# A graph network's one-pass attention layers: the next chunk's table look-ups move into the softmax's gaps, and the chunks at both ends of a layer get 16 tiles

## The chip, the cores and the metric

The kernel runs on one core of one Trainium2 chip. The metric is the time of one execution on the device in microseconds (us). Engines are named as in the profile: PE is TensorE (PEld its weight loads), DVE is VectorE, ACT is ScalarE, POOL is GpSimd, SP is SyncE.

## The reference, cut to what matters

Four graph blocks follow each other on 3125 nodes with 256 features and 53125 given edges; 3125 self-loops are appended. The changed code computes the attention of the second block and the three attention layers of the fourth. All four have 4 heads and this core:

```python
e = jax.nn.leaky_relu(al_s[src] + al_d[dst], 0.2)
emax = jax.ops.segment_max(e, dst, num_segments=num_nodes)
ee = jnp.exp(e - emax[dst])
denom = jax.ops.segment_sum(ee, dst, num_segments=num_nodes)
alpha = ee / (denom[dst] + 1e-16)
out = jax.ops.segment_sum(alpha[:, :, None] * h[src], dst, num_segments=num_nodes)
```

So each edge needs a score from its source and its target node, a softmax over all edges with the same target, and a weighted sum of the source rows by target.

## The kernel before, in words

A prologue (about half of the time) sorts the edges by target and runs the other blocks. Then each of the four one-pass layers goes once over the sorted edges. An edge tile is 128 edges, there are T = 440 tiles; a group is KF = 4 tiles, a pair is 2 tiles, and a chunk is CH = 24 tiles, that is 6 groups or 12 pairs. Before, a layer has NC = 19 chunks: 18 of 24 tiles and a last one of 8.

Per tile or group the work is this. POOL gathers the source rows of a tile, with their source terms, from DRAM by an indirect DMA (`fused_pool`, L1851) into a ring of 64 tiles. SP loads per group the edges' target numbers, broadcast to all partitions (`loc_rows`, L1877, two buffers), and four windows of the table of target terms (`dst_table`, L1883, five buffers); per chunk it loads eight blocks of run flags (L1867, L1871). ACT makes two one-hot matrices: `turn(g)` (L1909, L1910) for the look-up, into three buffers, and `choose(g)` (L1898, L1901) for the sum. PE does `look(c, g)` (L1942: one-hot times window, which gives each edge its target term) and `produce(q)` (L1958: source rows times the chosen one-hot, eight recorded matmuls of 128 columns for a pair, into one of four product banks). DVE does `score` (L2024, L2030: sum and leaky ReLU of a whole chunk), `soften` (the softmax, which runs back and forth between DVE, PE and ACT), `weigh(c, g)` (L2038: rows times attention) and `add(q)` (L2050: a pair's products into the sums).

Each engine runs its own list in program order, and semaphores join them. In `soften` DVE asks PE for transposes and small products and ACT for three exponentials (L1922 to L1924); while it waits it does the late pairs 6 to 11 and the late groups 4 and 5 of the chunk before (PE's products of these stand between the transposes). After it, DVE weighs groups 0 to 3 and adds pairs 0 to 5 of the present chunk, and then comes the next chunk's `score`, which needs all of that chunk's look-ups.

What sets the order of the look-ups: on ACT, the turns and two chooses of a chunk stand before its own exponentials, behind the last four chooses of the chunk before. On PE the look-ups of chunk c stand between pairs of chunk c-1: after pairs 0-1, 2-3, 4-5 and 6-7 one group each, and the last two groups after that. `turn(g)` waits until `look(g-3)` is done, SP's `loc_rows` for group g until `turn(g-2)` is done, and a window of group g until `look(g-5)` is done.

Of the kernel before, what the change touches and what calls it, by code (L numbers as in the profile page):

```python
# [49 lines left out]
KF = 4  # L50
# [1745 lines left out]
def by_head(row):  # L1796
    return row.rearrange("p (h c) -> p h c", h=H1)
# [16 lines left out]

CHUNKS = [(t, min(CH, T - t)) for t in range(0, T, CH)]
NC, NG, NQ = len(CHUNKS), T // KF, T // 2
# [9 lines left out]
def answered(layer, c, what):  # L1826

    return TOTALS_IN * (NC * layer + c) + what


def groups_of(c):
    t, n = CHUNKS[c]
    return range(t // KF, (t + n) // KF)


def pairs_of(c):
    t, n = CHUNKS[c]
    return range(t // 2, (t + n) // 2)


def fused_pool(m, pool, layer, tables):

    f = m.fz
    m.n.sync.wait(pool, tables)
    for g in range(NG):
        if g >= JD:
            pool.wait_ge(f.on_product, NQ * layer + 2 * (g - JD) + 2)
        if g >= JF:
            pool.wait_ge(f.on_scored, NC * layer + (g - JF) * KF // CH + 1)
# [37 lines left out]
def fused_scalar(m, act, step, layer):  # L1887

    f, a = m.fz, m.ag

    def choose(g):

        if g >= JF:
            act.wait_ge(f.on_product, NQ * layer + 2 * (g - JF) + 2)
        at = g % JF * KF
        for k in range(KF):
            t = g * KF + k
            last = act.activation(m.sel[:, at + k, :], a.iota, ACT.Abs, scale=-1.0, bias=a.loc[:, t:t + 1])  # L1898
# [12 lines left out]

    if not layer:
        a.begun.receive(act)
    f.begun.receive(act)
    for c in range(NC):
        groups = groups_of(c)
        for i, g in enumerate(groups):
            turn(g)
            if i < 2:
                choose(g)  # L1920
        act.wait_ge(f.on_shifted, NC * layer + c + 1)
        act.activation(f.first, f.shift, ACT.Exp)  # L1922
        act.activation(f.grown, f.shift, ACT.Exp)
        act.activation(f.shrunk, f.gap, ACT.Exp).then_inc(f.on_grown, 1)  # L1924
        for g in groups[2:]:
            choose(g)


def fused_tensor(m, pe, layer):
# [5 lines left out]
    def look(c, g):  # L1935

        if c:
            pe.wait_ge(f.on_scored, NC * layer + c)
        pe.wait_ge(f.on_turned, NG * layer + g + 1)
        pe.wait_ge(f.window_in[g % J], f.window0 + 16 * KF * (NG // J * layer + g // J + 1))  # L1940
        for k in range(KF):
            last = pe.matmul(f.reached[:, g * KF + k - CHUNKS[c][0], :], f.turned[:, g % 3, k, :],  # L1942
                             f.window[:, g % J, k, :], start=True, stop=True)
        last.then_inc(f.on_ald, 1)
# [31 lines left out]

    f.begun.receive(pe)
    for c in range(NC):
        old = list(pairs_of(c - 1)) if c else []
        groups = list(groups_of(c))  # L1980
        for i, g in enumerate(groups):
            for q in old[2 * i:2 * i + 2] if i < 4 else []:
                produce(q)
            look(c, g)
        for q in old[2 * len(groups):8]:
            produce(q)
        pe.wait_ge(f.on_scored, NC * layer + c + 1)
# [17 lines left out]
        out.then_inc(f.on_answered, 1)  # L2005
    for q in pairs_of(NC - 1):
        produce(q)


def fused_vector(m, dve, step, layer, slope, least, guard):  # L2010
# [50 lines left out]
    def soften(c, old, first):  # L2061
# [3 lines left out]
        through = f.through[:, b]  # L2065
        carried = by_head(f.on_row)[:, :, 0]
        chained, sums_chained = f.chained[b], f.sums_chained[b]
        before, sum_before = (by_head(x[1 - b][:, RF:2 * RF])[:, :, CH] for x in (f.chained, f.sums_chained))
        ops = (ALU.add, ALU.max)
        if old:  # L2070
            pairs, groups = list(pairs_of(c - 1)), list(groups_of(c - 1))

# [5 lines left out]
        dve.tensor_copy(f.ends, f.second[:, 0:P:P - 1]).then_inc(f.on_asked, 1)  # L2078
        if old:
            add(pairs[6], first)  # L2080

# [4 lines left out]
        step.mark(dve.tensor_scalar(f.gap, f.gap, 0.0, None, ALU.min))  # L2086
        if old:
            weigh(c - 1, groups[4])
            add(pairs[7], first)

# [3 lines left out]
        dve.tensor_tensor(f.shift, f.x, f.most, ALU.subtract).then_inc(f.on_shifted, 1)  # L2094
        if old:
            weigh(c - 1, groups[5])
            add(pairs[8], first)

# [4 lines left out]
        step.mark(dve.tensor_tensor(f.brought, sum_before, f.shrunk, ALU.mult))  # L2103
        if old:
            add(pairs[9], first)

# [9 lines left out]
                                    f.one_over.unsqueeze(2).to_broadcast(wide), ALU.mult))  # L2116
        if old:
            add(pairs[10], first)

        dve.wait_ge(f.on_answered, answered(layer, c, SUM_COLS_IN))  # L2120
        step(dve.scalar_tensor_tensor(f.second, led1, f.sum_cols[:, 1:2], f.first, ALU.mult, ALU.add))
        dve.scalar_tensor_tensor(f.total, leads1, f.sum_cols[:, 0:1], f.second, ALU.mult, ALU.add).then_inc(f.on_asked, 1)
        if old:
            add(pairs[11], first)
        t, n = CHUNKS[c]
        first = nodes(t, t + min(n, CH // 2))

# [3 lines left out]
        step(dve.tensor_tensor(f.attention[:, b].rearrange("p h t -> p (h t)"), f.grown_back, f.inverse, ALU.mult))  # L2131
        return first

# [9 lines left out]
    for c, (t, n) in enumerate(CHUNKS):  # L2143
# [463 lines left out]
```

## Time and profile before

| | us |
|---|---|
| median of 3 runs | 5880.7 (5878.96 to 5890.51) |
| the profiled execution's own time | 5873.99 |
| its span in the trace | 5872.2 |
| PE busy | 3581.8 (61%) |
| DVE busy | 3585.3 (61%) |
| ACT busy | 2313.5 (39%) |
| POOL busy | 3134.4 (53%) |

The busy times are of the whole execution and join stages with different limits, so they don't name the bound; the four one-pass layers have to be read by themselves. The mean granted PE clock is 0.711 of full speed.

### The profile page before, as it was taken

Reading aid. Unit: us, or ns where it says so; the run is one execution under the profiler, and the core shown is the slowest. Engines: PE = TensorE matmul, PEld = TensorE weight load, DVE = VectorE, ACT = ScalarE, POOL = GpSimd, SP = SyncE. Lnnn points to the kernel's source line nnn. Section 1 sums busy time; section 2 is a strip of 40 time slices with the busy share of each in tenths; the row PEclk is TensorE's granted clock in tenths of the full one; section 3 lists DMA queues with packets and bytes.
Section 4 is the critical chain, followed back from the end, with each engine's and each line's share of the span. In section 5 each row is a group of like instructions: output and inputs, shape, how many; then the busy total and the mean of one; then the engine's idle time right before and its main releaser. Section 6 shows DMA issues by size and latency. Waiting matters only on the chain.

```text
span 5872.2 us, 81750 instructions
## 1 busy us (share of the span) xinstructions
PE 3581.8 (61%) x20528; PEld 3247.2 (55%) x20528; DVE 3585.3 (61%) x8199; ACT 2313.5 (39%) x5490; POOL 3134.4 (53%) x3142
## 2 busy tenths in 40 slices
PE   5888834555235555931766726577765667656766
PEld 3788823444235544721666625466664666646666
DVE  3865525666784445144677756477774777657776
ACT  3011104333233332442555521455544555445555
POOL 0277756777737773002766400476634766257662
PEclk9555557788667777975777757677776777767777
DMA  3233337666313332005655420355534555255552
GB/s 104 73 95 87 89 16 210 193 197 198 90 33 92 93 92 65 0 6 120 143 127 129 98 44 1 104 139 131 127 81 115 140 128 131 64 132 138 128 129 70
DMA packets 716753, 609.76 MB, mean 104 GB/s; under 512 B 471000, under 2 KB 611659, under 8 KB 715568
## 3 DMA queue, kind: packets, MB, share of 16 engines
q0 software_dynamic: 140800, 357.94, 22.4%
q1 hardware_dynamic: 575649, 248.42, 18.1%
q8 instruction: 111, 1.82, 0.1%
q14 instruction: 193, 1.58, 0.1%
HBM read 563.62 MB, written 42.34 MB: 103 GB/s over the span
## 4 chain that ended last, share of the span: by engine, by line
PE 28%; POOL 24%; DVE 15%; issue 14%; ACT 14%; DMA 3%; SPq 1%; DVEq 1%; ACTq 0%; POOLq 0%; PEldq 0%
POOL sb_rows L522 15%; PE bank_low L1958 9%; POOL sorted_edges L487 7%; ACT sb_sel L1898 7%; PE bank_high L1942 6%; ACT sb_sel L1901 3%; DVE sb_sums L2050 3%; PE bank_low L1242 2%; PE bank_high L1958 2%; PE bank_high L1513 1%; POOL sb_rows L1851 1%; DVE sb_sums L875 1%; PE bank_low L1524 1%; PE bank_low L1027 1%; PE bank_high L1242 1%
## 5 line engine op out<-in xcount | busy, mean ns | idle before, releaser
L1851 POOL DMA_INDIRECT sb_rows<-row_table,sb_src_i x1120 | 1059.5, 946 | 1557.8 <-DMA dst_table<-sb_w 1102.0
L1851 POOL DMA_INDIRECT sb_h<-row_table,sb_src_i x640 | 605.5, 946 | 275.6 <-issue 182.6
L1958 PE MATMUL bank_low<-sb_sel,sb_rows 128*128 128x128 f32 x3360 | 610.9, 352 | 198.4 <-ACT sb_sel L1901 148.2
L2050 DVE TENSOR_TENSOR sb_sums<-sb_sums,bank_low 128x256 f32 x1320 | 554.4, 420 | 228.7 <-PE bank_low L1958 118.1
L1958 PEld LDWEIGHTS bank_low<-sb_sel,sb_rows 128*128 128x128 f32 x3360 | 564.5, 260 | 203.5 <-ACT sb_sel L1901 150.5
L522 POOL DMA_INDIRECT sb_rows<-v_table,sb_src_i x440 | 512.6, 1165 | 235.3 <-issue 131.0
L1942 PE MATMUL bank_high<-sb_sums 128*128 128x4 f32 x3520 | 465.1, 261 | 246.5 <-DMA sb_sums<-dst_table 217.8
L1942 PEld LDWEIGHTS bank_high<-sb_sums 128*128 128x128 f32 x3520 | 475.3, 214 | 249.6 <-issue 231.0
L522 POOL DMA_INDIRECT sb_rows<-k_table,sb_src_i x440 | 493.6, 1122 | 193.9 <-issue 134.0
L1898 ACT ACTIVATE sb_sel<-sb_w 128x128 f32<-128x128 f32 x1760 | 555.0, 385 | 0.0
L487 POOL DMA_INDIRECT sorted_edges<-sb_sums x440 | 447.3, 1017 | 126.4 <-issue 117.2
L1909 ACT ACTIVATE sb_sums<-sb_sums,sb_cols 128x512 f32<-128x512 bf16 x440 | 314.5, 715 | 470.3 <-DMA sb_sums<-loc_rows 289.4
L1958 PE MATMUL bank_low<-sb_sel,sb_h 128*128 128x128 f32 x1920 | 354.5, 356 | 118.1 <-ACT sb_sel L1901 84.2
L1958 PEld LDWEIGHTS bank_low<-sb_sel,sb_h 128*128 128x128 f32 x1920 | 329.0, 264 | 121.2 <-ACT sb_sel L1901 85.5
L1922 ACT ACTIVATE bank_high<-sb_sums 100x128 f32<-100x128 f32 x76 | 21.4, 281 | 817.0 <-DVE sb_sums L2094 817.0
L2038 DVE TENSOR_TENSOR sb_rows<-sb_rows,bank_low 128x1024 f32<-128x1024 f32 x280 | 332.1, 1212 | 2.1 <-DVE sb_sums L2150 0.5
L1027 PE MATMUL bank_low<-sb_sums,sb_rows 128*128 128x128 f32 x1056 | 194.8, 367 | 164.7 <-DVE sb_sums L983 164.4
L1910 ACT ACTIVATE sb_sums<-sb_sums 128x512 f32<-128x512 f32 x440 | 277.6, 631 | 14.0
L1901 ACT ACTIVATE sb_sel<-sb_sel 128x512 f32<-128x512 f32 x440 | 277.1, 630 | 13.9
L1027 PEld LDWEIGHTS bank_low<-sb_sums,sb_rows 128*128 128x128 f32 x1056 | 187.2, 278 | 172.3 <-DVE sb_sums L983 172.3
L679 PE MATMUL bank_low<-sb_sums,sb_w 128*128 128x256 f32 x220 | 99.9, 600 | 277.3 <-DVE sb_rows L707 273.7
L701 DVE TENSOR_TENSOR sb_rows<-sb_rows,sb_sums 128x2048 f32<-128x2048 f32 x55 | 126.2, 2294 | 222.0 <-DMA sb_rows<-k_table,sb_src_i 222.0
(391 smaller groups left out, 7668.7 us busy)
## 6 DMA issues: line engine op xcount, KB each, us to landing
sb_sums<-q_table SPq DMA_DIRECT2D x440, 128.0 KB
sb_sums<-loc_rows SPq DMA_DIRECT2D x440, 128.0 KB
sb_rows<-in_dst_row SPq DMA_DIRECT2D x55, 512.0 KB, 3.8
sb_sums<-dst_table SPq DMA_DIRECT2D x1760, 2.0 KB
sb_edge<-run_flags SPq DMA_DIRECT2D x288, 84.0 KB
sb_rows<-row_table,sb_src_i POOLq DMA_INDIRECT x1120
sb_rows<-in_efT SPq DMA_DIRECT2D x55, 260.0 KB
row_table<-sb_h SPq DMA_DIRECT2D x4, 2843.8 KB
```

The costliest lines, as they stand in the source:

```text
L487: pool.indirect_dma_start(out=m.sorted[:, :], out_offset=bass.IndirectOffsetOnAxis(ap=s.pos_now[:, j, k:k + 1], axis=0), in_=s.payload[:, ...
L522: pool.indirect_dma_start(out=m.rows[:, j * K + k, 0:width], out_offset=None, in_=table[:, :], in_offset=bass.IndirectOffsetOnAxis(ap=m.sr ...
L1027: last = pe.matmul(m.banks[b][:, (2 * i + f) * P:(2 * i + f + 1) * P], m.rows[:, j * K + k, f * P:(f + 1) * P], a.sel[j][:, k, :], start=T ...
L1851: pool.indirect_dma_start(out=ring_rows(m, t, 1)[:, 0, :], out_offset=None, in_=m.row_table[:, :], in_offset=bass.IndirectOffsetOnAxis(ap= ...
L1898: last = act.activation(m.sel[:, at + k, :], a.iota, ACT.Abs, scale=-1.0, bias=a.loc[:, t:t + 1])
L1901: act.activation(sel, sel, ACT.Relu, scale=-1.0, bias=1.0).then_inc(f.on_chosen, 1)
L1909: step(act.activation(out, f.loc_row[:, g % 2, :], ACT.Abs, scale=-1.0, bias=m.n.cols[:, 16:17]))
L1910: act.activation(out, out, ACT.Relu, scale=-1.0, bias=1.0).then_inc(f.on_turned, 1)
L1942: last = pe.matmul(f.reached[:, g * KF + k - CHUNKS[c][0], :], f.turned[:, g % 3, k, :], f.window[:, g % J, k, :], start=True, stop=True)
L1958: last = pe.matmul(f.products[q % 4][:, (2 * i + half) * P:(2 * i + half + 1) * P], row[:, half * P:(half + 1) * P], m.sel[:, t % RING, :] ...
L2038: dve.tensor_tensor(rows, rows, edges.unsqueeze(3).to_broadcast([P, KF, H1, D // H1]), ALU.mult).then_inc(f.on_weighed, 1)
L2050: dve.tensor_tensor(w, w, bank, ALU.add).then_inc(f.on_added, 1)
```

## The change

The list of chunks becomes 16 tiles, 17 times 24 tiles, and 16 tiles; there are still 19. On ACT the turns of the next chunk's groups 0 to 2 come before this chunk's exponentials, and those of groups 3 to 5, with two chooses, after this chunk's late chooses. On PE the next chunk's look-ups 0 to 2 come right after the last softmax products, ahead of pair 0; look-ups 3, 4 and 5 come after pairs 1, 3 and 5, and pairs 6 and 7 after them. A wait of `look` for the score of the chunk before is dropped, as the transposes ahead of it already wait for that. DVE's order stays, with rules for short chunks. No instruction of a kind is added or removed but for those that go with the chunks' sizes.

```diff
-CHUNKS = [(t, min(CH, T - t)) for t in range(0, T, CH)]
+ENDING = (T % CH + CH) // 2
+CHUNKS = [(0, ENDING)] + [(t, CH) for t in range(ENDING, T - ENDING, CH)] + [(T - ENDING, ENDING)]
...
+def chunk_of(g):
+    return sum(g * KF >= t for t, _ in CHUNKS) - 1
...
         if g >= JF:
-            pool.wait_ge(f.on_scored, NC * layer + (g - JF) * KF // CH + 1)
+            pool.wait_ge(f.on_scored, NC * layer + chunk_of(g - JF) + 1)
...
+    for g in groups_of(0):
+        turn(g)
+    for g in groups_of(0)[:2]:
+        choose(g)
     for c in range(NC):
-        groups = groups_of(c)
-        for i, g in enumerate(groups):
+        ahead = groups_of(c + 1) if c + 1 < NC else []
+        for g in ahead[:3]:
             turn(g)
-            if i < 2:
-                choose(g)
         act.wait_ge(f.on_shifted, NC * layer + c + 1)
...
-        for g in groups[2:]:
+        for g in groups_of(c)[2:]:
+            choose(g)
+        for g in ahead[3:]:
+            turn(g)
+        for g in ahead[:2]:
             choose(g)
...
-        if c:
-            pe.wait_ge(f.on_scored, NC * layer + c)
         pe.wait_ge(f.on_turned, NG * layer + g + 1)
...
+    for g in groups_of(0):
+        look(0, g)
     for c in range(NC):
         old = list(pairs_of(c - 1)) if c else []
-        groups = list(groups_of(c))
-        for i, g in enumerate(groups):
-            for q in old[2 * i:2 * i + 2] if i < 4 else []:
-                produce(q)
-            look(c, g)
-        for q in old[2 * len(groups):8]:
-            produce(q)
...
-    for q in pairs_of(NC - 1):
-        produce(q)
+        ahead = list(groups_of(c + 1)) if c + 1 < NC else []
+        for g in ahead[:3]:
+            look(c + 1, g)
+        for i, q in enumerate(pairs_of(c)[:8]):
+            produce(q)
+            if i % 2:
+                for g in ahead[3 + i // 2:4 + i // 2]:
+                    look(c + 1, g)
```

PE, from the last softmax products of a middle chunk on, before (L2002 and L2004 are these products, L1958 is a pair's, L1942 a look-up's):

```order
L2002 MATMUL bank_high<-sb_consts,sb_sums 128x100 [waits fused_softmax_asked]
L2004 MATMUL bank_high<-sb_consts,sb_sums 128x1 x2
L1958 MATMUL bank_low<-sb_sel,sb_rows 128x128 [waits fused_added,fused_weighed,fused_chosen]
L1958 MATMUL bank_low<-sb_sel,sb_rows 128x128 x3
L1958 MATMUL bank_low<-sb_sel,sb_rows 128x128 [waits fused_added]
L1958 MATMUL bank_low<-sb_sel,sb_rows 128x128 x3
L1942 MATMUL bank_high<-sb_sums 128x4 [waits windows_in4,fused_turned,fused_scored]
L1942 MATMUL bank_high<-sb_sums 128x4 x3
```

The same place of the change (the lines are now L2007, L2009, L1968 and L1952):

```order
L2007 MATMUL bank_high<-sb_consts,sb_sums 128x100 [waits fused_softmax_asked]
L2009 MATMUL bank_high<-sb_consts,sb_sums 128x1 x2
L1952 MATMUL bank_high<-sb_sums 128x4 [waits windows_in2,fused_turned]
L1952 MATMUL bank_high<-sb_sums 128x4 x3
L1952 MATMUL bank_high<-sb_sums 128x4 [waits windows_in3,fused_turned]
L1952 MATMUL bank_high<-sb_sums 128x4 x3
L1952 MATMUL bank_high<-sb_sums 128x4 [waits windows_in4,fused_turned]
L1952 MATMUL bank_high<-sb_sums 128x4 x3
L1968 MATMUL bank_low<-sb_sel,sb_rows 128x128 [waits fused_added,fused_weighed,fused_chosen]
L1968 MATMUL bank_low<-sb_sel,sb_rows 128x128 x3
```

Three look-ups now stand between the softmax's last products and the first pair, where before the first pair followed at once. At the other end of the same stretch, PE of the change just ahead of the next chunk's softmax (L1993 is its first transpose):

```order
L1952 MATMUL bank_high<-sb_sums 128x4 [waits windows_in2,fused_turned]
L1952 MATMUL bank_high<-sb_sums 128x4 x3
L1968 MATMUL bank_low<-sb_sel,sb_rows 128x128 [waits fused_added,fused_weighed,fused_chosen]
L1968 MATMUL bank_low<-sb_sel,sb_rows 128x128 x3
L1968 MATMUL bank_high<-sb_sel,sb_rows 128x128 [waits fused_added]
L1968 MATMUL bank_high<-sb_sel,sb_rows 128x128 x3
L1993 MATMUL bank_high<-sb_consts,sb_sums 100x128 [waits fused_scored]
```

The last look-up now has two pairs between it and the transpose, where before the last three look-ups stood directly ahead of it. ACT of the change, around the exponentials of a middle chunk (L1930; a turn is L1915 and L1916, a choose L1904 and L1907):

```order
L1904 ACTIVATE sb_sel<-sb_w 128x128 x3
L1907 ACTIVATE sb_sel<-sb_sel 128x512 [waits scalar_step]
L1915 ACTIVATE sb_sums<-sb_sums,sb_cols 128x512 [waits rows_of_edges_in0,fused_ald]
L1916 ACTIVATE sb_sums<-sb_sums 128x512 [waits scalar_step]
L1915 ACTIVATE sb_sums<-sb_sums,sb_cols 128x512 [waits rows_of_edges_in1,fused_ald]
L1916 ACTIVATE sb_sums<-sb_sums 128x512 [waits scalar_step]
L1915 ACTIVATE sb_sums<-sb_sums,sb_cols 128x512 [waits rows_of_edges_in0,fused_ald]
L1916 ACTIVATE sb_sums<-sb_sums 128x512 [waits scalar_step]
L1930 ACTIVATE bank_high<-sb_sums 100x128 [waits fused_shifted]
```

These three turns belong to the chunk after the one whose exponentials follow; before, six turns of the chunk's own groups stood here, two of them with a choose behind them.

## Rows read from the trace of the kernel before

**Rows 1.** Waits, whole execution: waiter, releaser, us in total, times, longest.

```profile
DVE sb_sums L2024 <- PE bank_high L1942: 266.3, 64, 6.1
POOL sb_rows L1851 <- DVE sb_sums L2030: 126.0, 34, 7.2
```

**Rows 2.** Timeline, a middle chunk of layer 0: start, duration, engine, line.

```profile
2849.14 0.60 PE L2004 MATMUL bank_high<-sb_consts,sb_sums 1*128 1x1 f32 x4
2851.94 3.48 DVE L2038 TENSOR_TENSOR sb_h<-sb_h,bank_low 128x1024 f32<-128x1024 f32 x3
2853.26 3.75 PE L1958 MATMUL bank_low<-sb_sel,sb_h 128*128 128x128 f32 x16 [3.51 <-ACT sb_sel L1901]
...
2864.91 3.05 PE L1942 MATMUL bank_high<-sb_sums 128*128 128x4 f32 x24
2868.09 0.26 DVE L2024 TENSOR_TENSOR sb_sums<-sb_rows,bank_high 128x96 f32<-128x96 f32 x1 [4.31 <-issue]
...
2875.43 0.28 ACT L1922 ACTIVATE bank_high<-sb_sums 100x128 f32<-100x128 f32 x1 [9.95 <-DVE sb_sums L2094]
...
2885.76 3.48 DVE L2038 TENSOR_TENSOR sb_rows<-sb_rows,bank_low 128x1024 f32<-128x1024 f32 x3
```

**Rows 3.** Windows: stretch, length, busy us of each engine, granted clock (PEclk), DMA.

```profile
2856.95:2867.15 10.20, 10.20 (x94) 10.20 (x93) 5.25 (x11) 4.12 (x7) 7.75 (x9) 1.00 0.77 171
2867.20:2868.70 1.50, 0.76 (x5) 0.67 (x4) 0.57 (x2) 0.00 (x0) 1.18 (x2) 0.50 0.55 174
2988.80:2996.80 8.00, 8.00 (x37) 8.00 (x38) 5.47 (x9) 5.03 (x10) 6.16 (x7) 0.50 0.66 155
2744.80:2761.90 17.10, 11.09 (x48) 10.68 (x48) 0.00 (x0) 11.05 (x20) 12.84 (x14) 0.50 0.74 168
2834.00:2868.00 34.00, 23.82 (x165) 22.36 (x165) 24.59 (x61) 19.18 (x45) 25.74 (x28) 0.79 0.60 139
```

**Rows 4.** The chain that ended last: two pairs and a look-up.

```profile
2894.48 1.89 PE bank_low L1958 x16
2896.37 0.79 PE bank_high L1942 x8
```

**Rows 5.** Timeline, PE, another chunk: two pairs, a look-up, the next pair.

```profile
2988.78 3.75 PE L1958 MATMUL bank_low<-sb_sel,sb_rows 128*128 128x128 f32 x16 [3.50 <-ACT sb_sel L1901]
...
2992.33 1.71 PE L1942 MATMUL bank_high<-sb_sums 128*128 128x4 f32 x8
...
2993.90 0.56 PE L1958 MATMUL bank_low<-sb_sel,sb_rows 128*128 128x128 f32 x1
```

**Rows 6.** Timeline, start of layer 0.

```profile
2733.85 0.94 POOL L1851 DMA_INDIRECT sb_rows<-row_table,sb_src_i  x1 [459.32 <-DMA dst_table<-sb_w]
...
2749.06 0.42 SPq L1877 DMA_DIRECT2D sb_sums<-loc_rows  x1
...
2753.00 0.72 ACT L1909 ACTIVATE sb_sums<-sb_sums,sb_cols 128x512 f32<-128x512 bf16 x1 [1.86 <-DMA sb_sums<-loc_rows]
...
2755.34 1.84 PE L1942 MATMUL bank_high<-sb_sums 128*128 128x4 f32 x8 [2.29 <-DMA sb_sums<-dst_table]
...
2766.30 0.26 DVE L2024 TENSOR_TENSOR sb_sums<-sb_rows,bank_high 128x96 f32<-128x96 f32 x1 [23.92 <-DMA sb_rows<-row_table,sb_src_i]
...
2771.95 0.28 ACT L1922 ACTIVATE bank_high<-sb_sums 100x128 f32<-100x128 f32 x1 [10.68 <-DVE sb_sums L2094]
...
2779.70 1.22 DVE L2038 TENSOR_TENSOR sb_rows<-sb_rows,bank_low 128x1024 f32<-128x1024 f32 x1
...
2797.95 0.22 DVE L2024 TENSOR_TENSOR sb_sums<-sb_rows,bank_high 128x64 f32<-128x64 f32 x1 [6.12 <-PE bank_high L1942]
```

**Rows 7.** Timeline, end of layer 0: last chunk's score, weighs and last add.

```profile
3376.17 0.19 DVE L2024 TENSOR_TENSOR sb_sums<-sb_h,bank_high 128x32 f32<-128x32 f32 x1 [0.59 <-issue]
...
3393.28 2.35 DVE L2038 TENSOR_TENSOR sb_h<-sb_h,bank_low 128x1024 f32<-128x1024 f32 x2
...
3401.23 0.97 DVE L2050 TENSOR_TENSOR sb_sums<-sb_sums,bank_high 128x256 f32 x2 [0.20 <-DVE sb_sums L2050]
```

More of the change, by code:

```diff
@@ L1812, in first_nodes @@
     return first
-CHUNKS = [(t, min(CH, T - t)) for t in range(0, T, CH)]
+ENDING = (T % CH + CH) // 2
+CHUNKS = [(0, ENDING)] + [(t, CH) for t in range(ENDING, T - ENDING, CH)] + [(T - ENDING, ENDING)]
+assert ENDING % KF == 0 and ENDING >= 4 * KF and CHUNKS[-2][0] + CH == T - ENDING
 NC, NG, NQ = len(CHUNKS), T // KF, T // 2
@@ L2066, in soften, with weigh_late, add_late @@
         carried = by_head(f.on_row)[:, :, 0]
+        filled = CHUNKS[c - 1][1] if c else CH
         chained, sums_chained = f.chained[b], f.sums_chained[b]
-        before, sum_before = (by_head(x[1 - b][:, RF:2 * RF])[:, :, CH] for x in (f.chained, f.sums_chained))
+        before, sum_before = (by_head(x[1 - b][:, RF:2 * RF])[:, :, filled] for x in (f.chained, f.sums_chained))
         ops = (ALU.add, ALU.max)
-        if old:
-            pairs, groups = list(pairs_of(c - 1)), list(groups_of(c - 1))
+        pairs, groups = (list(pairs_of(c - 1)), list(groups_of(c - 1))) if old else ([], [])
+        def weigh_late(i):
+            for g in groups[i:i + 1]:
+                weigh(c - 1, g)
+        def add_late(i):
+            for q in pairs[i:i + 1]:
+                add(q, first)
         dve.wait_ge(f.on_answered, answered(layer, c, X_IN))
@@ L2078, in soften @@
         dve.tensor_copy(f.ends, f.second[:, 0:P:P - 1]).then_inc(f.on_asked, 1)
-        if old:
-            add(pairs[6], first)
+        add_late(6)
         dve.wait_ge(f.on_answered, answered(layer, c, ROWS_IN))
@@ L2086, in soften @@
         step.mark(dve.tensor_scalar(f.gap, f.gap, 0.0, None, ALU.min))
-        if old:
-            weigh(c - 1, groups[4])
-            add(pairs[7], first)
+        weigh_late(4)
+        add_late(7)
         dve.wait_ge(f.on_answered, answered(layer, c, COLS_IN))
@@ L2094, in soften @@
         dve.tensor_tensor(f.shift, f.x, f.most, ALU.subtract).then_inc(f.on_shifted, 1)
-        if old:
-            weigh(c - 1, groups[5])
-            add(pairs[8], first)
+        weigh_late(5)
+        add_late(8)
         dve.wait_ge(f.on_grown, NC * layer + c + 1)
@@ L2103, in soften @@
         step.mark(dve.tensor_tensor(f.brought, sum_before, f.shrunk, ALU.mult))
-        if old:
-            add(pairs[9], first)
+        add_late(9)
         dve.wait_ge(f.on_answered, answered(layer, c, SUM_ROWS_IN))
@@ L2116, in soften @@
                                     f.one_over.unsqueeze(2).to_broadcast(wide), ALU.mult))
-        if old:
-            add(pairs[10], first)
+        add_late(10)
         dve.wait_ge(f.on_answered, answered(layer, c, SUM_COLS_IN))
@@ L2122, in soften @@
         dve.scalar_tensor_tensor(f.total, leads1, f.sum_cols[:, 0:1], f.second, ALU.mult, ALU.add).then_inc(f.on_asked, 1)
-        if old:
-            add(pairs[11], first)
+        add_late(11)
         t, n = CHUNKS[c]
-        first = nodes(t, t + min(n, CH // 2))
+        new = nodes(t, t + min(n, CH // 2))
         dve.wait_ge(f.on_answered, answered(layer, c, TOTALS_IN))
@@ L2131, in soften @@
         step(dve.tensor_tensor(f.attention[:, b].rearrange("p h t -> p (h t)"), f.grown_back, f.inverse, ALU.mult))
-        return first
+        return new
     step.mark(dve.memset(f.flags, 0.0))
@@ L2161, in fused_vector @@
             late = nodes(t + half, t + n)
-    for q in pairs:
-        add(q, first)
+    for q in pairs[6:]:
+        add(q, late)
     dve.wait_ge(f.on_added, T * (layer + 1))
```

## The prediction, written before the change was run

> **What bounds the kernel now.** I read the waits first. DVE's `score` waits on PE's look-ups 64 times, 4.2 us each [rows 1]: nearly every chunk of the four one-pass layers pays for them. Then the timeline of one chunk [rows 2]. I count from W, the start of `weigh` of group 0 (2851.94). PE ends the softmax's products at W-2.2 (2849.14 + 0.60) and stands still until W+1.32. The row blames ACT L1901, but the pair needs rows that DVE has weighed: three weighs take 3.48, so the first ends at W+1.16, just ahead of the pair. Choosing had been done; DVE is the releaser. From there PE has no pause until its last look-up ends at W+16.02 (2864.91 + 3.05), and `score` starts at W+16.15 after 4.31 us of idle DVE. DVE was ready at W+11.84, or W+12.5 with an estimated 0.65 for loading the node numbers. From `score` (2868.09) to the next W (2885.76) are 17.67 us of softmax. So a chunk takes 33.8 us in two halves: the softmax, a chain over three engines, and then a stretch that PE alone fills. Over layer 0, from the score of chunk 1 (2797.95) to that of chunk 18 (3376.17), the 17 intervals take 578.2 us, 34.0 each [rows 6, 7].
>
> POOL is the next limit. A gather of 0.94 us at a busy share of 0.75 (12.84 of 17.10) comes every 1.25 us [rows 3, 6]: 30.0 us for 24 tiles. It waits now for `score`, 34 times 3.7 us at one of its two targets [rows 1], so it has room but not much: no chunk can fall below 30.0 for long.
>
> PE's clock matters as much as its order. In the stretch of rows 2 it was granted full speed (2.4 GHz) from 2856.95, 3.7 us after the first pair; it fell to half after 2867.15, about two us into three look-ups that ran back to back. Another chunk stayed at half until 2996.8, 8.0 us after its first pair. Six look-ups at the start of a layer, with pauses, all ran at half [rows 3, 5]. At full speed two pairs take 1.89 and a look-up 0.79 [rows 4]; at half 3.55 (2988.78 to 2992.33) and 1.57 (to 2993.90) [rows 5]. So each us at half costs 0.47.
>
> **The change, part by part.** *Look-ups ahead of the first pair.* They take the 3.5 us in which PE stood still. At half speed three take 4.7 us, so pair 0 starts at W+2.5 instead of W+1.32; at full 2.4, and nothing is late. Bounds on the shift: 0 and 1.2; I take 1.2, since the clock was down at this place in the rows.
>
> *The rest of the stretch.* Up to the last look-up PE now has six pairs and six look-ups, at full speed 3 x 1.89 + 6 x 0.79 = 10.4. The same sum for before (eight pairs, six look-ups, 12.3, and 0.47 x 3.7 = 1.7 at half) gives W+15.35 where the row has W+16.02, so I add 0.6 to mine. The last look-up ends at W-2.2 + 10.4 + 0.6 + 0.47h = W+8.8 + 0.47h, h being the us at half from W-2.2 on. Behind it stand pairs 6 and 7 (1.89) and then the softmax's first transpose, which before came about 0.67 after the start of `score`. So `score` counts as if it started 1.2 after the last look-up: W+10.0 + 0.47h. DVE's own path (add of pair 5, node numbers) ends about as late, 1.0 after the look-up. Three cases, each with 17.67 of softmax added:
> - Clock rises 3.7 us after the first pair, as in rows 2: h = 4.7 + 3.7 = 8.4, W+13.95, chunk 31.6.
> - Clock up through the look-ups and down only briefly: h at most 3.7, W+11.7; DVE alone needs W+12.5 less its waits for products; the chunk is then bound by the gathers, 30.0.
> - Clock rises 8.0 after the first pair: h = 12.7, W+16.0, chunk 33.7.
>
> Two chunks in three in the first case and one in the second make 31.1; that is my forecast for the mean. The mix is a choice: the time at which the clock falls shifts from chunk to chunk, so some look-ups will still meet it up.
>
> *Dropped wait and the moved turns.* The wait for the earlier score costs nothing to drop; the transposes ahead had to wait for it. Turns 3 to 5 need look-ups 0 to 2 and come after the late chooses on ACT, which sits idle 9.95 us ahead of the exponentials [rows 2]. Turn 5 needs a target row that SP issues only when turn 3 is done, and a row takes 3.94 us from issue to turn (2749.06 to 2753.00) [rows 6]: look-up 0 ends at W-0.6, turn 3 (0.72 for its first half, an estimated 1.35 in all) at W+0.8, the row is there at W+4.8, turn 5 ends at W+6.1, and PE asks for it past W+11. Hidden. The three turns ahead of the exponentials stand in SP's queue behind 8 flag DMAs (an estimate of 4 us): two landings in series bring turn 2 of the next chunk to about W+18.3, and the exponential, 7.34 after `score` [rows 2], is due at W+21.3 in the 31.6 case. Hidden with 3 us to spare; queued behind it on ACT are the exponentials, and all engines wait for these.
>
> *First chunk of 16 tiles.* Eight gathers fewer, 10.0 us; but the fourth look-up ended at 2757.18 [rows 6], so the first score comes at about 2757.4, 8.9 sooner. Its exponential, 5.65 after the score in the row, now waits for three turns of chunk 1. Bounds: 0, or two landings, 8; I take 5. Then the stretch after W (18.25 us, 2779.70 to 2797.95) shortens like the others, to 13.95: 4.3 sooner. The score of chunk 1 comes 8.2 us sooner.
>
> *End.* Chunk 1 has two late pairs in its softmax instead of six, and no late weigh: about 3 us less (chunk 0, with none, needs 13.4 against 17.67). The last interval has four look-ups instead of six, 2 less. The last chunk has 16 tiles instead of 8: the row's 8.9 us from W to the last add [rows 7] becomes three weighs to W+3.5, two pairs added by W+6.1, a weigh to W+7.3 and six adds of 1.0: W+13.4. That costs 4.5.
>
> *Sum of a layer:* 17 x 31.1 - 5 = 523.7 against 578.2, so -54.5; with -8.2 and +4.5 it is -58.2. In general 17P - 586.9 for a mean chunk of P. Four layers: -233. The profiled execution took 5874.0 (span 5872.2), so 5641; the median of the runs shown lies 6.7 higher, which would make 5648; I give 5645, between the two.
>
> **The rivals.** *A: the clock gives it back.* PE's half-speed time grows by the look-ups that now stand ahead of the pairs, and look-up 3 parts the pairs that follow. If the rise comes as late as in rows 5 in most chunks, P is 33.7, -14 a layer, 5820. For it: it has been seen. Against it: it was seen in one of the two stretches that I show, and the mean of 34.0 is close to the ordinary 33.8. Chance 0.17.
>
> *B: the clock stays up.* Then the gathers bind, P = 30.0, -77 a layer, 5566 to 5573. Against it: look-ups alone met a falling clock, and six of them at a layer's start did not raise it. Chance 0.16. A rule stands behind it: the Trainium skill (TensorE: Matmul & The Clock Gate, What's actually happening) says that the throttled state is the default and that activity releases it. By that rule, look-ups that fill PE's pause should help the clock, and the sum would be 5570; the rows here speak for only part of it.
>
> *C: gathers slow down.* A DVE that is busier than 0.72 of a chunk could hold up POOL. At 10% slower gathers a chunk is 33.0, -26 a layer, 5770. Against it: POOL's busy share, waits aside, is 0.75 with DVE at 0.00 and 0.76 with DVE at 24.59 of 34.00 [rows 3]. Chance 0.03. The Trainium skill (SBUF — State Buffer, Who interferes with whom) says that DVE and GpSimd lock a shared port pair against each other, which could delay GpSimd's making of descriptors; by it the sum would move towards that 5770, and the rows show no sign of such a lock.
>
> *D: slower.* The three turns that now precede the exponentials arrive late. Each us of lateness goes straight into P, since softmax stands still. The break-even is P = 34.5, that is 3.4 us late on the mean, or some 6 more on the two landings and flags than I estimate. At 5 us late P is 36.1, +27 a layer, 5980. [...] Against it: 3 us to spare. Chance 0.06.
>
> *E: the place of the look-ups was not what `score` waited for*, and the gain is only that of the ends: within 0.2%. PE's full stretch up to the wait speaks against it. Chance 0.03.
>
> **How the numbers follow.** The forecast (P from 30.5 to 32.5, 5600 to 5735) has 0.55. From 5570, the gathers' floor, to 5790, which takes in B, C and half of A, is the range. Its ends leave out D, E and the worse half of A. About 0.2% (12 us) is what a measurement can tell from no change. Faster by more: forecast, A, B and C, 0.91; same: E, 0.03; slower: D, 0.06.
>
> **What would show it.** DVE's wait for look-ups ahead of `score` falls from 4.2 us to under 1; three look-ups stand between W-2.2 and W+2.5; chunks come every 30 to 32 us, of unequal length, by when the clock rises; POOL's wait for `score` nearly vanishes; the first score comes 9 us sooner after the first gather; and the last chunk takes 13 us after its W. I am wrong if PE's granted clock stays at half past W+8 in most chunks, or if ACT ends its third turn after `shift` is ready.

## The result, and the profile after

The change took 5818.4 us (median of 4 runs, 5803.9 to 5828.6), the kernel before 5879.8 beside it: ratio 0.989 [0.986, 0.992], so 1.1% faster where 4.0% was forecast. The profiled execution took 5824.0 (span 5822.2), 50.0 less than that of before.

The waits of the kernel after, DVE's and POOL's (columns as in [rows 1]):

```profile
DVE sb_sums L2061 <- PE bank_low L1968: 271.4, 265, 2.3
...
DVE sb_sums L2035 <- issue: 56.1, 72, 1.2
...
POOL sb_rows L1857 <- DVE sb_sums L2041: 109.0, 34, 4.8
```

The wait of `add` for the same products in the kernel before:

```profile
DVE sb_sums L2050 <- PE bank_low L1958: 118.1, 162, 1.3
```

The wait of `score` (now L2035) for look-ups, 266.3 in [rows 1], is gone from the list, as forecast. But waits of `add` (L2061) for the products of pairs grew from 118.1 to 271.4 us, and POOL still waits for `score`: 109.0 against 126.0, where the prediction let this wait nearly vanish. So 153 of the 266 us came back as waits for pairs, and the chunk hardly became shorter. Start and end of layer 0 (timeline, as [rows 6] and [rows 7]):

```profile
2739.27 0.95 POOL L1857 DMA_INDIRECT sb_rows<-row_table,sb_src_i  x1 [460.24 <-DMA dst_table<-sb_w]
...
2763.00 0.22 DVE L2035 TENSOR_TENSOR sb_sums<-sb_rows,bank_high 128x64 f32<-128x64 f32 x1 [15.20 <-DMA sb_rows<-row_table,sb_src_i]
...
2771.45 0.72 ACT L1915 ACTIVATE sb_sums<-sb_sums,sb_cols 128x512 f32<-128x512 bf16 x1 [1.29 <-DMA sb_sums<-loc_rows]
...
2772.85 1.28 ACT L1930 ACT_TABLE_LOAD   x1
...
2774.14 0.28 ACT L1930 ACTIVATE bank_high<-sb_sums 100x128 f32<-100x128 f32 x1
...
2798.67 0.26 DVE L2035 TENSOR_TENSOR sb_sums<-sb_rows,bank_high 128x96 f32<-128x96 f32 x1 [0.30 <-issue]
...
3365.18 0.22 DVE L2035 TENSOR_TENSOR sb_sums<-sb_h,bank_high 128x64 f32<-128x64 f32 x1 [0.69 <-issue]
...
3396.10 0.98 DVE L2061 TENSOR_TENSOR sb_sums<-sb_sums,bank_high 128x256 f32 x2 [0.20 <-DVE sb_sums L2061]
```

From the score of chunk 1 to that of chunk 18 are 566.5 us, against 578.2 before: 33.3 a chunk, where 30.8 was forecast. Two chunks of this layer show why, a long one and a short one. First the long one (timeline, PE's rows and the score, weigh and exponential; W is 3082.76):

```profile
3065.14 0.25 DVE L2035 TENSOR_TENSOR sb_sums<-sb_rows,bank_high 128x96 f32<-128x96 f32 x1 [0.79 <-issue]
...
3072.42 0.28 ACT L1930 ACTIVATE bank_high<-sb_sums 100x128 f32<-100x128 f32 x1 [4.06 <-DVE sb_sums L2111]
...
3079.73 0.31 PE L2007 MATMUL bank_high<-sb_consts,sb_sums 100*128 100x100 f32 x1 [2.08 <-DVE sb_sums L2136]
...
3080.50 4.98 PE L1952 MATMUL bank_high<-sb_sums 128*128 128x4 f32 x24
...
3082.76 3.48 DVE L2049 TENSOR_TENSOR sb_rows<-sb_rows,bank_low 128x1024 f32<-128x1024 f32 x3
...
3085.34 3.76 PE L1968 MATMUL bank_low<-sb_sel,sb_rows 128*128 128x128 f32 x16
...
3088.89 1.71 PE L1952 MATMUL bank_high<-sb_sums 128*128 128x4 f32 x8
...
3090.46 2.05 PE L1968 MATMUL bank_low<-sb_sel,sb_rows 128*128 128x128 f32 x8
...
3092.30 1.91 PE L1968 MATMUL bank_high<-sb_sel,sb_rows 128*128 128x128 f32 x8
...
3096.94 0.95 PE L1952 MATMUL bank_high<-sb_sums 128*128 128x4 f32 x8
...
3099.28 0.25 DVE L2035 TENSOR_TENSOR sb_sums<-sb_h,bank_high 128x96 f32<-128x96 f32 x1 [0.79 <-issue]
```

The short one, its score, its W and the score after it:

```profile
2965.48 0.26 DVE L2035 TENSOR_TENSOR sb_sums<-sb_rows,bank_high 128x96 f32<-128x96 f32 x1 [0.79 <-issue]
...
2983.45 3.48 DVE L2049 TENSOR_TENSOR sb_rows<-sb_rows,bank_low 128x1024 f32<-128x1024 f32 x3
...
2996.72 0.19 DVE L2035 TENSOR_TENSOR sb_sums<-sb_rows,bank_high 128x32 f32<-128x32 f32 x1 [0.79 <-issue]
```

The granted clock (windows, columns as in [rows 3]; the first two rows are the short chunk, the next two the long one, and the last one is layer 0 from the score of chunk 1 to that of chunk 18):

```profile
2981.88:2988.70 6.82, 6.82 (x34) 6.82 (x34) 5.57 (x9) 3.75 (x6) 5.30 (x6) 0.50 0.59 138
2988.70:2996.72 8.02, 8.02 (x73) 8.02 (x73) 5.36 (x12) 5.26 (x13) 6.06 (x7) 1.00 0.66 158
...
3080.86:3094.52 13.66, 13.66 (x67) 13.66 (x66) 8.79 (x15) 7.92 (x17) 10.30 (x12) 0.50 0.61 152
3094.52:3104.76 10.24, 6.49 (x54) 5.80 (x54) 7.08 (x20) 3.79 (x6) 4.63 (x6) 1.00 0.58 112
2798.96:3365.44 566.48, 452.48 (x2730) 430.82 (x2728) 416.50 (x1019) 327.45 (x759) 371.73 (x393) 0.76 0.55 127
```

In the long chunk PE's clock falls to half 0.4 us into the three look-ups and stays there for 13.66 us, busy all the time, until two more pairs have followed the first two. In the short one it is at half for 6.82. The same instructions took 34.1 us from score to score in one and 31.2 in the other.

So that kernels can be compared, the next table gives means over the 64 chunks 1 to 16 of the four layers, each worked out from that kernel's trace: the time from score to score, from score to W, from W to the next score, from W to the first pair, and the time h at half clock from W-2.2 to the last look-up (the h of the prediction). The table counts `score` from its second operation, the leaky ReLU, which starts 0.3 us behind the first; the rows here and the prediction count it from the first. Fillers are idle products on PE, explained below. The last two kernels are versions made from the findings.

| kernel | time | chunk | score to W | W to score | pair 0 | h |
|---|---|---|---|---|---|---|
| before | 5879.8 | 34.21 | 17.43 | 16.78 | 1.32 | 7.84 |
| the change | 5818.4 | 33.42 | 17.19 | 16.23 | 2.66 | 12.22 |
| ends alone | 5858.6 | 34.19 | 17.24 | 16.95 | 1.32 | 7.98 |
| order alone | 5837.5 | 33.46 | 17.37 | 16.08 | 2.55 | 11.98 |
| turn of chunk 0 moved | 5798.7 | 33.17 | 17.18 | 15.98 | 2.70 | 11.55 |
| six pairs in a run | 5749.7 | 32.39 | 18.01 | 14.38 | 2.85 | 9.07 |
| fillers | 5657.8 | 30.55 | 17.19 | 13.36 | 3.13 | 1.60 |
| fillers in the softmax | 5643.9 | 30.72 | 17.28 | 13.44 | 1.32 | 4.69 |
| fillers at the look-ups | 5962.2 | 35.30 | 17.19 | 18.10 | 6.56 | 11.86 |
| fillers, old order | 5830.8 | 33.88 | 18.08 | 15.80 | 1.32 | 0.37 |
| same, new turns | 5865.0 | 34.10 | 18.75 | 15.35 | 1.32 | 0.12 |
| new turns alone | 5952.6 | 35.19 | 18.19 | 17.00 | 1.32 | 8.85 |
| fillers spread | 5581.3 | 29.89 | 17.16 | 12.72 | 1.43 | 0.00 |
| same, short start | 5569.8 | 29.73 | 17.22 | 12.51 | 1.44 | 0.00 |

### The profile page after: what moved, and what is told of

It reads as the page before. It is cut to its first block, busy times and chain, and to the rows that moved or that the text cites. A ratio compares the mean times of both kernels' runs of the same rounds, so it can differ in the third digit from the quotient of the medians.

```text
span 5822.2 us, 81750 instructions
## 1 busy us (share of the span) xinstructions
PE 3775.3 (65%) x20528; PEld 3444.1 (59%) x20528; DVE 3599.0 (62%) x8195; ACT 2336.6 (40%) x5490; POOL 3143.7 (54%) x3142
## 4 chain that ended last, share of the span: by engine, by line
PE 30%; POOL 24%; DVE 22%; issue 15%; SPq 3%; DMA 3%; DVEq 2%; ACT 2%; ACTq 0%; POOLq 0%; PEldq 0%
POOL sb_rows L522 16%; PE bank_high L1952 9%; PE bank_low L1968 9%; POOL sorted_edges L487 8%; DVE sb_sums L2061 7%; PE bank_low L1242 3%; PE bank_high L1968 2%; PE bank_high L1513 2%; DVE sb_sums L875 1%; PE bank_low L1524 1%; PE bank_high L1242 1%; DVE sb_sums L2068 1%; PE bank_high L2009 1%; SPq L1889 1%; DMA dst_table<-sb_w 1%
## 5 line engine op out<-in xcount | busy, mean ns | idle before, releaser
L1952 PE MATMUL bank_high<-sb_sums 128*128 128x4 f32 x3520 | 638.8, 310 | 239.5 <-DMA sb_sums<-dst_table 236.1
L2061 DVE TENSOR_TENSOR sb_sums<-sb_sums,bank_low 128x256 f32 x1320 | 555.4, 421 | 385.7 <-PE bank_low L1968 271.4
L1952 PEld LDWEIGHTS bank_high<-sb_sums 128*128 128x128 f32 x3520 | 646.0, 280 | 242.8 <-issue 234.0
L1915 ACT ACTIVATE sb_sums<-sb_sums,sb_cols 128x512 f32<-128x512 bf16 x440 | 317.8, 722 | 878.4 <-DMA sb_sums<-loc_rows 710.8
L1968 PE MATMUL bank_low<-sb_sel,sb_rows 128*128 128x128 f32 x3360 | 622.3, 357 | 45.1 <-issue 45.1
L1968 PEld LDWEIGHTS bank_low<-sb_sel,sb_rows 128*128 128x128 f32 x3360 | 577.3, 265 | 47.9 <-issue 47.8
L1904 ACT ACTIVATE sb_sel<-sb_w 128x128 f32<-128x128 f32 x1760 | 555.2, 386 | 0.0
L1968 PE MATMUL bank_low<-sb_sel,sb_h 128*128 128x128 f32 x1920 | 355.3, 358 | 39.6 <-issue 39.6
L1968 PEld LDWEIGHTS bank_low<-sb_sel,sb_h 128*128 128x128 f32 x1920 | 330.5, 265 | 41.2 <-issue 41.2
L1916 ACT ACTIVATE sb_sums<-sb_sums 128x512 f32<-128x512 f32 x440 | 277.6, 631 | 14.1
L1907 ACT ACTIVATE sb_sel<-sb_sel 128x512 f32<-128x512 f32 x440 | 277.1, 630 | 13.9
L972 DVE TENSOR_TENSOR sb_rows<-sb_rows,sb_edge 128x2048 f32<-128x2048 f32 x55 | 126.1, 2292 | 221.8 <-DMA sb_rows<-v_table,sb_src_i 217.6
```

Of the source, the lines that this page charges most:

```text
L1968: last = pe.matmul(f.products[q % 4][:, (2 * i + half) * P:(2 * i + half + 1) * P], row[:, half * P:(half + 1) * P], m.sel[:, t % RING, :] ...
```

## The experiments

**Two halves: the ends alone, the order alone.** The first kernel has only the new list of chunks, the second only the new order on ACT and PE:

```diff
 # e1: the new CHUNKS, fused_scalar and fused_tensor in the order of before
 # e2:
-CHUNKS = [(0, ENDING)] + [(t, CH) for t in range(ENDING, T - ENDING, CH)] + [(T - ENDING, ENDING)]
+CHUNKS = [(t, min(CH, T - t)) for t in range(0, T, CH)]
```

> Only the new list of chunks (16, 17 x 24, 16), with the old order of turns and look-ups. Theory 'clock': the ends and the order pay apart, and the order's share was held back by the half clock in the stretch after the softmax. Then the ends alone give about -9 at the start of a layer (eight gathers fewer) and +4.5 to +7 at its end, some -2 to -4 a layer: 5865 to 5872, chunks of 33.8 to 34.0 as before. Rival 'ends only': the order gave nothing at all and the ends all of the gain: 5818, with chunks of 33.3.

> Only the new order of turns and look-ups, with the old list of chunks (18 x 24, 8). Theory 'clock': most chunks still take 34.1, since the granted clock rises only some 9 us after the first pair, and a few take 30.7 to 31.3; mean 33.2 to 33.5, -8 to -13 a layer, +5 at the start of a layer for an exponential that now waits for three turns: 5840 to 5865. Rival 'ends only': 5880, no change. Rival 'the ends cost and the order paid': 5790 to 5810.

Measured: 5858.6, ratio 0.9959 [0.9945, 0.9972], and 5837.5, 0.9926 [0.9912, 0.9939]. Against 5879.6 beside them that is -21 and -42; the sum, -63, is the change's -61. Both times lie just below the ranges that I expected. The ends paid a little more than their terms (-3.7 a layer, -15), and the order, the main part, only -42 of -218.

**Does the order of pairs set the clock's rise?** Look-ups 3 to 5 go behind pair 5:

```diff
-            if i % 2:
-                for g in ahead[3 + i // 2:4 + i // 2]:
+            if i == 5:
+                for g in ahead[3:]:
                     look(c + 1, g)
```

> The change with look-ups 3, 4 and 5 moved behind pair 5 (pairs 0 to 5 in one run, then three look-ups, then pairs 6 and 7). Theory 'clock': in the long chunks look-up 3 (1.6 us at half) parts the first pairs and the clock rises only behind pairs 2 and 3; with pairs in one run it rises some 3 us sooner, 1.6 us less for each of these chunks and a few more short ones: mean 31.5 to 32.8, total 5740 to 5790. Rival 'sum of work': PE has the same pairs and look-ups up to the last look-up, so nothing changes, 5805 to 5830.

Measured: 5749.7, 0.9785 [0.9771, 0.9798], within the range of the theory. Windows of one chunk and of layer 0 (score of chunk 1 to that of chunk 18):

```profile
2997.54:3007.78 10.24, 9.71 (x44) 9.52 (x45) 6.99 (x13) 4.94 (x9) 7.80 (x9) 0.50 0.56 132
3007.78:3014.61 6.83, 6.83 (x63) 6.83 (x62) 5.13 (x11) 4.47 (x12) 4.83 (x6) 1.00 0.68 170
2791.47:3340.23 548.76, 446.98 (x2737) 424.74 (x2735) 414.74 (x1019) 327.58 (x759) 372.53 (x394) 0.72 0.56 132
```

Here the first pair began at 3004.51, and the clock rose 3.3 us later. In the 64 chunks the rise never came later than 6 us after the first pair; in the change it came later than 6 us in 48 of 64, and before in 12 of 64. The same pairs and look-ups in another order gave 69 us. The layer's mean clock is 0.72, below the 0.76 of the change, and yet its chunks are shorter: what counts is where PE is slow, not the mean. The softmax took 0.8 more (score to W), all of it ahead of the exponentials: the clock fell again at 3014.61, so pairs 6 and 7 and the first transposes behind them ran at half.

**Holding the clock up.** Idle products (the identity by itself, into a part of a bank that nothing reads) where PE waits:

```diff
+    def fill(n):
+        for _ in range(n):
+            pe.matmul(m.banks[5][:, P:2 * P], m.ident, m.ident, start=True, stop=True)
...
+        fill(6)
         ends_to_rows(f.ends, ENDS, c)
+        fill(6)
         rows_to_cols(f.chained[c % 2], CHAIN, f.cols, c)
+        fill(4)
         for q in old[8:10]:
             produce(q)
+        fill(6)
...
+        fill(2)
         rows_to_cols(f.sums_chained[c % 2], SUM_CHAIN, f.sum_cols, c)
+        fill(10)
...
             look(c + 1, g)
+            fill(3)
```

> The change with idle products added on PE (128 x 128 f32, the identity by itself, into a part of a bank that nothing reads): 6, 6, 4, 6, 2 and 10 of them where PE waits in the softmax, and 3 behind each look-up ahead of pair 0; 43 a chunk, nothing else is changed. Theory 'clock': the granted clock stays at full through the look-ups and the first pairs; look-ups and pairs from W-2.2 on take 12.3 + 1.1 instead of 18.5, chunks fall to the 30.0 of the gathers or somewhat above, 30.0 to 31.0: 5590 to 5670. Rival 'the order of waits, not the clock': the fillers are only more work ahead of pair 0, 1.1 us at full and 2.0 at half: chunks of 34.5 to 36, 5880 to 5960. Rival 'turns or gathers late': no change, 5818.

Two parts of it alone: the first kernel below is without the last `fill(3)`, the second has nothing but it.

```diff
 # e5
-            fill(3)
 # e10: the other way round, only this fill(3)
```

> As the kernel with fillers, but without the three behind each look-up: idle products only where PE waits in the softmax (34 a chunk). Theory 'the clock falls at the look-ups': from the last filler to the first pair nearly 4 us hold only softmax products and look-ups, the granted clock falls there in most chunks and is up again some 3 to 7 us later; chunks of 30 to 32.5, mean 31 to 32, 5670 to 5740. Rival 'the softmax's gaps are what lets the clock fall': as fast as with all fillers or faster, as pair 0 comes 2 us sooner: 5620 to 5660.

> The change with three fillers behind each look-up ahead of pair 0 and none in the softmax. Theory 'the softmax's gaps are where the clock is lost' (the kernel with fillers in the softmax alone was as fast as with all): the clock is already at half when the look-ups begin, the fillers are 4 us more of half-speed work ahead of pair 0, and nothing is won: 5830 to 5900. Rival 'it is products close to the pairs that count, wherever they stand': the clock rises at or soon after the first pair, chunks of 31 to 32.5: 5700 to 5770.

Measured: 5657.8, 0.9626 [0.9613, 0.9639]; softmax alone 5643.9, 0.9606 [0.9593, 0.9618]; at the look-ups alone 5962.2, 1.0144 [1.0128, 1.0159]. So 34 products a chunk that compute nothing saved 174 us. For the softmax alone the time lies in the range of the rival, not of the theory that I held; still, what the theory says is in the table: the clock falls for a while (h 4.69), but pair 0 comes at W+1.32 again. A filler costs about 0.24 us at full (ten took 2.50 in one row, with the end of the last) and 0.43 at half: fillers at the look-ups alone leave h at 11.9, and nine of them move pair 0 by 3.9, from W+2.66 to W+6.56. That is what I had reckoned, but a chunk grew by 1.9, more than my range allowed.

**Is the order worth anything once the clock is up?** The same fillers on the ends-alone kernel, seven of them ahead of pair 0, and two after each of look-ups 3 and 4; then with ACT's turns in the new order; and these turns without fillers:

```diff
 # e6: the ends-alone kernel, with the fillers of the softmax and
             look(c, g)
+            if 3 <= i < len(groups) - 1:
+                fill(2)
...
         out.then_inc(f.on_answered, 1)
+        fill(7)
 # e11: e6 with fused_scalar of the change; e12: the ends-alone kernel with fused_scalar of the change
```

> The kernel with the new list of chunks alone (old order of turns and look-ups), with the same fillers in the softmax, seven of them between the softmax's last products and pair 0, and two between the last three look-ups each. It prices the new order with the clock held up. Theory 'the order pays once the clock is up': eight pairs and six look-ups from W+1.3 on take 12.3 and the fillers 0.9, the score comes 14 to 15 behind W against 12.5 to 13.4 with the new order; mean chunk 31.2 to 32.2 against 30.6: 5690 to 5760. Rival 'the clock was all and the order nothing': 5640 to 5665, as the new order with fillers.

> The fillers on the old order of PE's look-ups, as in the run that gave 5831, but with ACT's turns in the new order. That run held the clock up and still took 33.9 a chunk: the score came 15.8 behind W where PE's own sum (pairs and look-ups from W+1.3 on, 12.3, and fillers of 0.9) says 14.6 to 15.0, and the last turn of a chunk ended only at W+13.7, since the turns queue behind the late chooses. Theory 'PE's order alone is worth the rest': the turns are out of the way, the score comes at W+15.0, chunks of 33.0 to 33.3: 5770 to 5800. Rival 'the turns were the second bound and PE's order is worth little': chunks of 31 to 32, 5680 to 5740.

> The new list of chunks and ACT's turns in the new order, PE's look-ups in the old order, no fillers: the half of the change on ACT alone. Theory 'PE bounds the old order at half clock': nothing is won by earlier turns, and chunk 0's exponentials are 4 us late: 5855 to 5880. Rival 'the turns held back the look-ups': 5810 to 5835.

Measured: 5830.8, 0.9923 [0.9909, 0.9938]; 5865.0, 0.9970 [0.9959, 0.9981]; 5952.6, 1.0123 [1.0108, 1.0137]. All three missed my numbers upwards. The first says the most: with h at 0.37 the old order still takes 33.88 a chunk. Fillers give the old order 28 us (5858.6 to 5830.8) and the new one 161 to 175; the new order gives 40 without fillers and 173 to 187 with them. But not all of these 173 to 187 are the order's. Rows of the old order with fillers (L1949 is a look-up, L1942 a filler in two records, and the window is the stretch behind a score):

```profile
2961.28 2.77 PE L1942 MATMUL bank_high<-sb_consts 128*128 128x128 f32 x12
...
2990.39 0.95 PE L1949 MATMUL bank_high<-sb_sums 128*128 128x4 f32 x8
...
2991.20 0.69 PE L1942 MATMUL bank_high<-sb_consts 128*128 128x128 f32 x4
...
2991.73 0.95 PE L1949 MATMUL bank_high<-sb_sums 128*128 128x4 f32 x8
```

```profile
2960.55:2963.96 3.41, 2.93 (x14) 2.85 (x15) 2.25 (x7) 0.00 (x0) 1.90 (x2) 0.50 0.39 74
```

Two fillers add 0.53 to the step from one look-up to the next (2991.20 to 2991.73), so the four of a chunk add 1.1. And in 56 of the 64 chunks the clock was at half for a while behind the score, 4.4 us on the mean of all, a stretch that h leaves out; the six fillers there took 2.77, and the softmax was 0.8 longer than in the new order (18.08 against 17.28). Of the 3.2 us a chunk between 33.88 and 30.72 that leaves an estimated 1.3 for the order itself. Whether fewer or other fillers would serve the old order better was not tried. The other two kernels show why turns and look-ups must move together. ACT's rows in a chunk of the last kernel:

```profile
2902.27 0.22 DVE L2034 TENSOR_TENSOR sb_sums<-sb_rows,bank_high 128x64 f32<-128x64 f32 x1 [3.81 <-PE bank_high L1952]
...
2911.34 0.72 ACT L1915 ACTIVATE sb_sums<-sb_sums,sb_cols 128x512 f32<-128x512 bf16 x1 [2.02 <-DMA sb_sums<-loc_rows]
...
2912.63 0.26 ACT L1930 ACTIVATE bank_high<-sb_sums 100x128 f32<-100x128 f32 x1
```

The third turn waits for its row, and the exponential stands right behind it, 10.4 us after the score, where the change has 7.3 (3065.14 to 3072.42). Over the 64 chunks the exponentials start 1.97 us after DVE has their input in this kernel, 1.27 in the one with fillers, and 0.03 in the change. With PE's old order the look-ups end just ahead of the score, and `turn(g)` waits until `look(g-3)` is done, so buffers for the next turns come free late. That is rival D, in a kernel where it happens.

**Chunk 0's turn, and the findings together.** The first diff is the turn alone; the spread kernel has it too, with other places for fillers and look-ups; the last one has another list of chunks besides, with the rules that a chunk of two groups and a full last chunk need:

```diff
 # e7
+        early = 3 if c else 2
-        for g in ahead[:3]:
+        for g in ahead[:early]:
             turn(g)
...
+        for g in ahead[early:3]:
+            turn(g)
         for g in groups_of(c)[2:]:
 # e8: in the softmax 5, 5, 4, 6, 2, 9 fillers (chunk 0: 2, 2, 0, 7, 1, 4), and
+        for g in ahead[:2]:
+            fill(3)
+            look(c + 1, g)
+        fill(2)
+        after = {1: 2, 3: 3, 4: 4, 5: 5}
         for i, q in enumerate(pairs_of(c)[:8]):
             produce(q)
+            if i in after:
+                for g in ahead[after[i]:after[i] + 1]:
+                    look(c + 1, g)
 # e9: e8 with
+ENDING = T % CH
+CHUNKS = [(0, ENDING)] + [(t, CH) for t in range(ENDING, T, CH)]
```

> The change with one step moved: in chunk 0 only two turns of chunk 1 stand ahead of the exponentials, the third stands right behind them. In the trace chunk 0's exponentials wait some 4 to 5 us for that third turn. Theory: 3 to 4.4 us a layer sooner, 5800 to 5808. Rival 'given back': the clock settles the lengths of the chunks that follow, and nothing is left of it at the end of a layer: 5815 to 5820.

> All findings together: the turn of chunk 0 moved as in the run before; fillers ahead of look-ups 0 and 1 (3 each) and 2 ahead of pair 0, look-ups 2, 3, 4, 5 behind pairs 1, 3, 4, 5; 5, 5, 4, 6, 2 and 9 fillers in the softmax, and in chunk 0 only 2, 2, 0, 7, 1 and 4, as its softmax runs at half clock and has no old pairs. With the first fillers 15 of 64 middle chunks still met a fall of the clock, 3.2 us each, and chunk 0 lost some 4 us to fillers at half clock. Theory: those go, chunks come at 29.8 to 30.0, bound by the gathers, -40 to -48, and at the start -7 a layer: 5570 to 5610. Rival 'the fall moves to another place': chunks of 33 remain one in four, 5625 to 5660.

> The kernel with the spread fillers, with the list of chunks 8, 18 x 24 (the short chunk first, none at the end). With the clock up the gathers bind: in that kernel the last score came 13 us behind the last gather of the layer, as the chunk ahead of it has to wait for its own gathers, and the last add 31 us behind that score. Theory: with 24 tiles at the end the last score comes 2 to 6 us behind the last gather, some 9 us sooner, and the last chunk takes some 4 to 5 us more after it: -4 to -5 a layer, 5560 to 5567. Rival 'the start gives it back': the chunk of 8 tiles has only four pairs to cover the next chunk's turns and look-ups, the third chunk's score comes late by as much: 5578 to 5590.

Measured: 5798.7, 0.9881 [0.9863, 0.9900]; 5581.3, 0.9496 [0.9484, 0.9508]; 5569.8, 0.9474 [0.9461, 0.9487]. The 20 us between the moved turn and the change are not clear of noise: executions of the one took 5794.7 to 5821.4, of the other 5803.9 to 5828.6. In the traces the score of chunk 1 came 1.9 us a layer sooner, 7.5 in all. In the spread kernel all of the 64 chunks run at full from W-2.2 to the last look-up, and the score waits for the gathered rows instead (windows and timeline of layer 0):

```profile
2784.77:3317.25 532.48, 502.75 (x4254) 479.20 (x4252) 433.84 (x1075) 337.48 (x786) 379.81 (x402) 1.00 0.60 139
```

```profile
3030.20 0.26 DVE L2051 TENSOR_TENSOR sb_sums<-sb_rows,bank_high 128x96 f32<-128x96 f32 x1 [1.03 <-DMA sb_rows<-row_table,sb_src_i]
```

POOL waits 0.3 us for a score in the whole execution, and 440 gathers take 550 us in each layer: the floor of 30.0 a chunk that the prediction took from [rows 3] and [rows 6]. The last kernel is 5.3% faster than the one before, and by the medians 4.3% faster than the change. Its list (8, then 18 of 24) gained 11.5 us, less than the 16 to 20 that I expected (4 to 5 a layer). The last score did come sooner, 2.4 to 3.0 us behind the last gather instead of about 12.7; but the last add came 6.8 later behind that score than in the spread kernel, where I had allowed 4 to 5. The start gave nothing back that shows: the gathers of a layer end 550 us after the first in both.

## Why the prediction was wrong

*What held.* The wait for look-ups was the right place, and it vanished. Start: the score of chunk 1 came 8.7 sooner after the first gather (mean of the four layers; forecast 8.2), though by luck in the parts: the first score came 9.6 sooner (forecast 8.9), chunk 0's exponential 3.5 late (5), and the stretch behind W was 2.6 shorter (4.3). That exponential waits for the third turn. In layer 0 it comes 11.1 us after the score (2763.00 to 2774.14) instead of 5.65 in [rows 6]; 1.28 of that is ACT's load of the exponential's table, which before lay in a wait and now stands behind the third turn. The layers were 5.5, 3.8, 2.7 and 2.2 late, and only the first two have such a load. End: the last add came 5.5 later after the last score (forecast 4.5). The 5 taken off for the short neighbours came out at 4.7: the first of the 17 intervals was 3.1 and the last 1.6 below the mean of the others. Pair 0 came at W+2.66 (forecast W+2.5). The formula W+10.0+0.47h for the score is right to half a us: a line through the 64 chunks gives 10.59+0.46h, or 10.27+0.46h with `score` counted from its first operation, as the formula counts it. For the long chunk above (h 13.66) it says W+16.4 and the row has W+16.5; for the short one (6.82) W+13.2, and the row has W+13.3.

*The step that failed* is the size of h: "Two chunks in three in the first case and one in the second". That mix meant h at 6.8 (two thirds of 8.4, one third of 3.7); the mean was 12.2. The 5.4 us between them, at 0.47 each, are 2.5 a chunk, and over 17 chunks and four layers 172 us, which is the whole distance from 5645 to 5818. (Without the first and the last of the 17 intervals, as the forecast means it, the mean chunk took 33.6 where 31.1 was forecast: the same 2.5.) I had seen one chunk of before with a rise 3.7 after the first pair and one with 8.0, and took the first for the ordinary one. Before, it was (52 of 64). In the changed kernel the late one became ordinary (48 of 64), and in these 48 the clock was at half past W+8, the sign that I had named for being wrong. Rival A, "the clock gives it back", with 5820 and a chance of 0.17, is what happened. By the two lines through the chunks (before 12.75+0.51h, the change 10.59+0.46h) the new order took 2.2 us out of the stretch, while the price of the half clock in it rose from 4.0 (0.51 x 7.84) to 5.6 (0.46 x 12.22): 1.6 of the 2.2 were given back.

*The rule behind rival B.* The Trainium skill (TensorE: Matmul & The Clock Gate, What's actually happening) says that activity releases the throttle. That agrees with the fillers in the softmax (h 4.69 instead of 12.22); but the look-ups that the change put into PE's pause were no help: three took 4.98 us in the long chunk, where the full-speed row of [rows 4] gives 3 x 0.79. Another sentence of that page of the Trainium skill (Loop structure matters more than you think) fits this case better: "Whether your matmuls stay warm is determined by **your loop nest**". The same pairs and look-ups in three orders gave h of 7.8, 12.2 and 9.1, and PE stayed at half for 13.66 us in which it did not wait.

*What stays open.* In the change, chunks with the same instructions come in two lengths, and one kind follows its own for many chunks (34.1 to 34.5 in most of layer 0, 30.7 to 31.3 at a few places). Why one chunk gets the early rise and the next does not was not settled; the runs show only that six pairs in a row remove the late rise (0 of 64 later than 6 us), and that the spread fillers remove the half clock from the stretch (h 0.00). With the fillers on the old order, W to score (15.5 from its first operation) is 0.5 to 0.9 us longer than PE's own sum of 14.6 to 15.0; moving the turns took 0.45 of that away and cost 0.7 in the softmax.

## What to carry to other kernels

Where PE is on the path, cost a move of its work at both levels of the granted clock, and read over many chunks, not two, when the clock rises: filling a pause with work that runs at half can give back all that the pause was worth. Before rearranging such a stretch, try to hold the clock with idle products in the waits of the phase ahead of it; here the order was worth 40 us without them and 173 to 187 with them, though a part of that is what they cost in the old order. Two engines' orders that hand buffers to each other have to move together: the turns alone cost 94 us.

## What the runs showed of the hardware that was not expected

PE busy without a pause (13.66 of 13.66 us, three look-ups, two pairs, a look-up, two pairs and part of another look-up) stayed at half clock. Fillers in the waits of the softmax shortened the time at half in the look-ups and pairs behind them (h 12.22 to 4.69, 5818.4 to 5643.9 us); fillers among the look-ups did not (h 11.86, 5962.2 us). The mean granted clock of a layer and its time went opposite ways (0.76 at 33.3 a chunk in layer 0 of the change, 0.72 at 32.3 with six pairs in a run). Gathers kept their 1.25 us when DVE was busy for 0.81 of a layer (433.84 of 532.48) and PE for 0.94 (502.75).
